# Zeros of a weights' matrix written from 8 KB per partition, out of the place of x's first sixteen blocks

## What was changed

The place of x's first 16 blocks (128 partitions x 2048 f32, 8 KB per partition) is cleared by one more memset of VectorE. Zeros of panels 0 to 11 of the weights' matrix are read from it, four blocks (8 KB of a partition) at a time; a remainder of fewer than four blocks is written as before, and so are the edge panel, the diagonals and the counts' matrix. ScalarE's queue no longer loads these 16 blocks of x at the start; SyncE's queue loads them after the last zeros of the weights' matrix, and VectorE waits for all three loads before the first norm.

```diff
+        X_LATE = 4 * GROUP
+        wide_zeros = X[:, 0:X_LATE, :].rearrange("p (a b) d -> p a (b d)", a=1)
...
-                                write_zeros(into[:, at:at + n, :], zero_block(P, n, w))
+                                wide = n // GROUP * GROUP
+                                if wide:
+                                    write_zeros(into[:, at:at + wide, :].rearrange("p (n a) c -> p n (a c)", a=GROUP),
+                                                spread(wide_zeros, 1, wide // GROUP))
+                                if wide < n:
+                                    write_zeros(into[:, at + wide:at + n, :], zero_block(P, n - wide, w))
...
             zero_weights()
+            sp.dma_start(X[:, 0:X_LATE, :], x_in[0:X_LATE * P, :].rearrange("(b p) d -> p b d", p=P)).then_inc(x_loaded, 16)
...
         def scalar(act):
-            act.dma_start(X[:, 0:NB - 1, :], x_in[0:(NB - 1) * P, :].rearrange("(b p) d -> p b d", p=P)).then_inc(x_loaded, 16)
+            act.dma_start(X[:, X_LATE:NB - 1, :], x_in[X_LATE * P:(NB - 1) * P, :].rearrange("(b p) d -> p b d", p=P)).then_inc(x_loaded, 16)
...
             v.memset(zeros[:, :], 0.0).then_inc(own.up(), 1)
+            v.memset(wide_zeros, 0.0).then_inc(own.up(), 1)
             v.memset(diagonal, 0.0).then_inc(own.up(), 1)
...
         def norm_x_vector(v, own, settle):
-            v.wait_ge(x_loaded, 32)
+            v.wait_ge(x_loaded, 48)
```

## The computation

```python
edge_index = jnp.stack([src, dst])
h = jnp.maximum(_layernorm(x), 0.0)
x = x + gcn3(h, edge_index, edge_weight, ...)       # three GCN layers, degree-normalised
h = jnp.maximum(_layernorm(x), 0.0)
x = x + gin(h, edge_index, edge_weight, ...)        # (h + sum of weighted neighbours) through two dense layers
h = jnp.maximum(_layernorm(x), 0.0)
x = x + attention(h, edge_attr_128, edge_weight1, ..., src, dst)   # softmax over the edges of a node
h = jnp.maximum(_layernorm(x), 0.0)
x = x + sage(h, edge_index, ...)                    # mean of neighbours, rows normalised
```

## Baseline

| what | value |
|---|---|
| median of three runs | 7111.12 us (7110.55 to 7115.7) |
| the profiled execution's own time | 7110.98 us |
| its span | 7109.2 us |
| mean granted TensorE clock | 0.787 |
| TensorE matmul busy, share of the span | 63% |
| GpSimd busy, share of the span | 36% |
| VectorE busy, share of the span | 31% |
| HBM written over the span | 335.21 MB |

### Its profile

How to read it: one execution, slowest core, us unless ns; L and a number is a source line. 1 busy time by engine, 2 the same in 40 slices (tenths; PEclk the granted TensorE clock), 3 DMA queues, 4 the chain that set the end, 5 groups by cost and what they waited for, 6 DMA issues and landing times.

```text
span 7109.2 us, 62698 instructions
## 1 busy us (share of the span) xinstructions
PE 4511.7 (63%) x19847; PEld 2427.8 (34%) x19847; DVE 2220.9 (31%) x5542; ACT 1363.8 (19%) x3363; POOL 2584.5 (36%) x2459
## 2 busy tenths in 40 slices
PE   2223610012997349433339899999788888886999
PEld 2122500001443124111114444444355555554444
DVE  5233840027000030000000210200388888886101
ACT  1223720000000000000000000000266666663000
POOL 2655057747000420777770000000366666651000
PEclk6555555556999679555559999999899999997999
DMA  9999300001889437111117788777455555553787
GB/s 345 346 346 355 135 14 1 1 1 64 308 335 418 177 136 296 62 43 42 43 54 285 276 309 305 267 293 289 139 130 129 129 129 130 129 113 113 276 302 257
DMA packets 539472, 1336.79 MB, mean 188 GB/s; under 512 B 101303, under 2 KB 302668, under 8 KB 483832
## 3 DMA queue, kind: packets, MB, share of 16 engines
q1 hardware_dynamic: 439845, 1253.83, 49.9%
q0 software_dynamic: 77456, 58.23, 4.2%
q10 hardware_dynamic: 21843, 20.72, 0.9%
HBM read 999.69 MB, written 335.21 MB: 188 GB/s over the span
## 4 chain that ended last, share of the span: by engine, by line
PE 54%; issue 16%; another core or an unknown queue 11%; DVE 7%; ACT 4%; DVEq 3%; DMA 3%; ACTq 1%; SPq 0%; POOL 0%; POOLq 0%
PE psum L1078 35%; PE psum L1366 3%; PE psum L1331 3%; DMA pool<-graph 3%; PE psum L1342 3%; PE psum L1324 3%; DVEq L600 2%; ACT pool L1435 2%; ACT pool L1440 2%; DVE OT L2286 1%; PE psum L1317 1%; PE psum L1309 1%; DVE OT L1924 1%; PE psum L956 1%
## 5 line engine op out<-in xcount | busy, mean ns | idle before, releaser
L1078 PE MATMUL psum<-pool,work 128*128 128x512 f32 (+2 forms) x6370 | 2880.7, 605 | 604.4 <-issue 525.1
L1078 PEld LDWEIGHTS psum<-pool,work 128*128 128x128 f32 (+1 forms) x6370 | 1245.8, 197 | 2173.1 <-issue 2066.6
L849 POOL DMA_INDIRECT graph<-work x782 | 809.3, 1035 | 885.0 <-DMA graph<-zeros 643.5
L849 POOL DMA_INDIRECT graph<-ew_col,work x782 | 781.1, 999 | 468.3 <-issue 240.2
L903 POOL DMA_INDIRECT gath<-table,src_col x520 | 513.3, 987 | 339.3 <-PE psum L1317 224.7
L1606 ACT ACTIVATE OT<-OT,col_bias 128x512 f32<-128x512 f32 (+1 forms) x39 | 27.1, 697 | 2622.9 <-DVE OT L1934 1747.8
L893 POOL MEMSET work<- 128x10976 f32 x1 | 9.2, 9244 | 1325.2 <-PE psum L1203 1325.2
L2179 DVE TENSOR_SCALAR pool<-psum,OT 128x512 bf16<-128x512 f32 x524 | 351.2, 743 | 400.9 <-remote 315.6
L1908 DVE TENSOR_TENSOR OT<-OT,psum 128x512 f32<-128x512 f32 x48 | 33.0, 687 | 1302.5 <-PE psum L1078 722.3
L970 PE MATMUL psum<-pool 128*128 128x5 bf16 (+1 forms) x3136 | 144.1, 169 | 457.6 <-issue 300.4
L1011 PE MATMUL psum<-pool 128*32 128x16 bf16 x832 | 40.8, 178 | 578.3 <-issue 547.7
(11 more groups left out here) (367 smaller groups left out, 4809.0 us busy)
## 6 DMA issues: line engine op xcount, KB each, us to landing
pool<-graph SPq DMA_DIRECT2D x420, 1792.0 KB
graph<-zeros SPq DMA_DIRECT2D x84, 1792.0 KB, 20.3
graph<-zeros SPq DMA_DIRECT2D x24, 4096.0 KB
pool<-edge_attr SPq DMA_DIRECT2D x832, 64.0 KB
pool<-graph SPq DMA_DIRECT2D x20, 1672.0 KB
pool<-step_masks SPq DMA_DIRECT2D x624, 48.0 KB
pool<-rel_rows SPq DMA_DIRECT2D x208, 128.0 KB
graph<-ew_col,work POOLq DMA_INDIRECT x782
```

Of the source, the lines that this page charges most:

```text
L849: gp.indirect_dma_start(out=graph[which][:, :], out_offset=bass.IndirectOffsetOnAxis(ap=place[:, t:t + 1], axis=0), in_=values[:, t:t + 1] ...
L1078: ins = pe.matmul(psum[:, bank, 0:w], source[0:n, b, :], ring[0:n, m % RING, (b - lo) * w:(b - lo + 1) * w], start=(b == 0), stop=(b == NB ...
```

## Measured

The edit hardly moved the run time (+0.15%).

The changed kernel took 7121.34 us (median of 32 runs, 7109.43 to 7134.63), against 7111.27 us (7101.86 to 7119.35) for the kernel before in runs beside it: a ratio of 1.0015, 95% interval 1.001 to 1.002. It is slower by 10 us. The forecast was 7109 us, 2 us under the kernel before, with a range of 7075 to 7128 us.

A forecast was written before the change was run, and what follows sets the result against it. The prediction took the comparing of edges, not the zeros, to end the first stage. Its terms summed to -5 to +2 us, likeliest about -2 us, giving 7109 us, with a range of 7075 to 7128 us.

The forecast's parts named there:

- A lighter start of ScalarE's queue: At the start: ScalarE's queue without x's first blocks may return as much as the new memset costs VectorE, under 2 us.
- The late end of the zeros: End of the zeros' writing, about 770 us: may come 20 to 40 us sooner, but nobody waits for it then.
- The start of the scatter matters little: First stage: windows and scatters of 88 windows sum to the same end near 920 us, whenever the scatter starts.
- Zeros that come sooner: Before GpSimd's first scatter at about 111 us: faster zeros start it at most about 5 us earlier.
- The late load of x and the memset: Load issued near 490 us, wanted at 941 us, delays nothing; memset costs VectorE under 2 us near the start.
- The strongest way to slower: Scatter, 111 to 450 us: 8 KB packets hold up its small packets; 10% is about 34 us, giving 7145 us.

## Afterwards

### Why the prediction was right or wrong

The main cause first. The zeros' 8 KB rows, which SyncE's queue writes over the weights' matrix, share the DMA engines with the small loads that ScalarE issues ahead of its first instruction. Most of its 64 KB loads took 2.2 to 2.6 us to issue in place of about 1.2 us, and the first two 7.6 and 5.5 us in place of 1.7 and 2.8 us. So ScalarE started at 110.6 us in place of 85.1 us, and the windows in which the edges are compared stood behind it (VectorE for 37.5 us, 8.7 us before). GpSimd can scatter a batch of edges only when VectorE has written their places in the matrix, so its first scatter began at 131.1 us in place of 111.2 us. The plan, which VectorE makes after its last window and on which the rest of the scatter waits, ended 17.9 us later. With the 8 KB rows in the two panels written in that time alone, the kernel took 7117.5 us; with them in all the other panels, 7110.9 us; with all of them, but those loads issued elsewhere and later, 7098.6 us. The kernel before took 7108.6 to 7111.3 us beside these.

- **A lighter start of ScalarE's queue may return as much as the memset costs (under 2 us): the step that failed.** The prediction took ScalarE's queue as a small gain at the start and gave no term to how long ScalarE stands behind it, nor to what the larger rows do to its loads. The wait was in the trace of before: ScalarE's first instruction came after 84.2 us of "issue", with loads on its queue all the way, and VectorE's windows had a hole of 8.7 us behind it. The queue did begin its loads of weights 7 us earlier, and then took 62 us for the row of loads in place of 30 us. A gain of up to 2 us was forecast for this step; the whole change cost 10 us in the medians.
- **The late end of the zeros is worth nothing: right.** The zeros were forecast to end 20 to 40 us sooner with no gain. The last of them before the first pass were issued at 733 us in place of 763 us, the rate rose from 384 to 415 GB/s between 48 and 110 us, and the time did not fall.
- **The start of the scatter matters little, since the windows and the scatter sum to the same end whenever it starts: not borne out.** In all eight profiled executions the plan's last tile came 825 to 831 us after the first scatter, while that scatter began anywhere from 98.6 to 131.1 us. Two of them part the scatter's start from the windows'. With x loaded late and all rows of 2 KB, the first places came 8.4 us earlier than before but the scatter waited for zeros and began only 2.3 us earlier; the plan's end came 1.2 us earlier. With 4 KB rows the places came 0.5 us later, the scatter 4.6 us earlier and the plan's end 7.4 us earlier. These are single profiles, and no run moved the scatter alone, so the link is likely and not shown.
- **Zeros that come sooner start the scatter at most about 5 us earlier: right in size.** The gap from the first places to the scatter shrank from 6.1 to 0.5 us. This gain is in the result, hidden under the 25.5 us by which the places came late: it is why the scatter was 19.9 us late and no more.
- **The late load of x and the memset cost nothing: right.** These two alone took 7108.2 us against 7109.8 us before. The load was issued at 455 us (about 490 us forecast) and was wanted at 958.8 us.
- **The strongest way to slower, 8 KB packets holding up the small packets of the scatter: the right kind of mechanism on the wrong queue.** The scatter did not suffer: 302 scatters between 112 and 600 us with 2 KB and with 8 KB rows, once ScalarE's loads were out of the way.
- **The size.** 7109 us were forecast and 7121.3 us measured. That is inside the range and within 0.2%, but by luck: the range was made wide for the scatter's packets and for the windows, not for ScalarE's loads. 2 us faster was forecast as likeliest, and the kernel is slower beyond the interval.

The chain in the eight profiled executions, with the medians (one profile each, so single microseconds mean little; the last column is the median less that of the kernel before in the runs beside it):

| kernel | ScalarE's first instruction, us | first places, us | first scatter, us | last tile of the plan, us | median, us | against before, us |
|---|---|---|---|---|---|---|
| loads moved, 8 KB | 47.9 | 92.7 | 98.6 | 925.8 | 7098.6 | -11.2 |
| loads moved, 2 KB | 47.2 | 92.5 | 101.8 | 927.1 | 7100.1 | -8.5 |
| 4 KB | 85.6 | 105.7 | 106.7 | 932.4 | 7104.7 | -5.0 |
| x late, 2 KB | 76.7 | 96.7 | 108.9 | 938.6 | 7108.2 | -1.5 |
| 8 KB from panel 2 on | 78.6 | 98.7 | 109.8 | 940.8 | 7110.9 | +1.1 |
| before | 85.1 | 105.2 | 111.2 | 939.8 | 7111.3 | 0 |
| 8 KB in panels 0 and 1 | 101.6 | 121.7 | 122.2 | 948.1 | 7117.5 | +8.9 |
| changed (8 KB) | 110.6 | 130.6 | 131.1 | 957.7 | 7121.3 | +10.1 |

The rows stand in the order of the first scatter, and the medians rise in the same order, though neighbours mostly lie within each other's intervals; in the order of ScalarE's start they would not rise (4 KB rows). The profiled execution of the changed kernel was 11 us slower than its median, so 18 us in the plan's column stand beside 10 us in the last.

What stays open: why the changed kernel's runs spread over 25 us (7109 to 7135), why its first two loads of weights took 7.6 and 5.5 us, whether the first scatter's start by itself sets the plan's end, and whether the 4 KB rows' 5 us against before are real; their interval includes no difference.

### What to carry to other kernels

A large write in the background is not free just because nobody waits for its end. Here the size of its rows set how long most small loads beside it took to issue, and the engine that issued them ahead of its own work paid for that in time. Before rows are merged, look for the "issue" time of engines whose queues hold many small loads, and keep rows small, or the loads elsewhere, while these are under way. Here moving those loads to a queue whose engine computes nothing, and to a later time, brought the kernel 9 to 11 us under the one before, and the 8 KB rows themselves brought nothing that these runs can show. And before a wait is put down as harmless, follow what it releases: the few microseconds between the first places and the first scatter seem to have gone through to the end.

### What the runs showed of the hardware that was not expected

- ScalarE could not run ahead of its queue. A 64 KB load of 512 B rows held it mostly about 1.2 us beside 2 KB zero rows, mostly 1.3 to 1.5 us (three took 2.8 to 5.5 us) beside 4 KB rows, and mostly 2.2 to 2.6 us beside 8 KB rows; its eleven loads of weights together took 15.9 us before, 20.7 us beside 4 KB rows and 34.8 us beside 8 KB rows.
- With 4 KB rows the zeros' queue and ScalarE's got almost equally many packets through while both had work: 900 and 897 from 58.8 to 68.6 us.
- The indirect scatters of GpSimd did not mind the larger rows: 302 in 488 us beside 2 KB and beside 8 KB rows.
- While GpSimd scattered, TensorE got through 3 matmuls per us of a kind that it runs at 9 per us otherwise, both with the DMA engines full; its granted clock was 0.50 (1.2 GHz) in both. What slows it there was not tested.
